# A chain of four conditional layers: mixing matrices multiplied first, and the low-rank down product in two column tiles

**Profile.** One profiled execution on the slowest core, in us unless ns is written; L12 is line 12 of the kernel. 1 busy time (PEld: TensorE's weight loads), 2 busy tenths in 40 slices (PEclk: granted clock), 3 DMA queues, 4 the chain that ended last, 5 costly groups with the idle time before them and its releaser, 6 DMA issues.

```text
span 445.2 us, 6313 instructions
## 1 busy us (share of the span) xinstructions
PE 397.3 (89%) x2122; PEld 200.6 (45%) x2122; DVE 300.4 (67%) x651; ACT 175.0 (39%) x295; POOL 156.1 (35%) x175
## 2 busy tenths in 40 slices
PE   0035889899999999999999999999999999999993
PEld 0012444334654455544654465445554464446442
DVE  6737889984778476965696468838685669653521
ACT  0063535233454354436344445434543543352411
POOL 3382853372006520454025600761055303300402
PEclk9996989899999999999999999999999999999999
DMA  7880100031004010311013100401030102200101
GB/s 175 199 210 3 51 2 1 1 112 49 0 2 136 23 47 0 105 52 50 0 35 118 53 0 0 149 21 35 0 129 28 49 0 77 78 0 0 49 0 47
DMA packets 25475, 23.22 MB, mean 52 GB/s; under 512 B 18360, under 2 KB 20664, under 8 KB 25464
## 3 DMA queue, kind: packets, MB, share of 16 engines
q0 software_dynamic: 6688, 18.10, 12.5%
q10 hardware_dynamic: 16064, 1.44, 2.7%
q1 hardware_dynamic: 2712, 3.54, 2.4%
HBM read 18.88 MB, written 4.19 MB: 52 GB/s over the span
## 4 chain that ended last, share of the span: by engine, by line
PE 71%; DVE 14%; ACTq 6%; issue 4%; ACT 2%; DVEq 1%; POOL 1%
PE bank L394 20%; PE bank L396 20%; PE bank L395 20%; ACTq L592 4%; PE bank L538 4%; PE bank L492 3%; PE bank L494 2%; DVE hf L863 2%; DVE diag L737 1%; DVE hs L723 1%; PE bank L477 1%; DVE wgu L724 1%; DVE bgu_blk L724 1%; DVE diag L723 1%; DVE x2f L783 1%
## 5 line engine op out<-in xcount | busy, mean ns | idle before, releaser
L394 PE MATMUL bank<-x2s,wgu 128*128 128x512 f16 x256 | 97.8, 382 | 2.3 <-DVE hf L863 2.0
L395 PE MATMUL bank<-x2s,wgu 128*128 128x512 f16 x256 | 97.7, 382 | 0.0
L396 PE MATMUL bank<-x2s,wgu 128*128 128x512 f16 x256 | 97.5, 381 | 0.0
L664 ACT ACTIVATE silu<-bank 128x512 f32<-128x512 f32 x64 | 38.1, 595 | 110.7 <-PE bank L492 110.5
L863 DVE SCALAR_TENSOR_TENSOR hf<-bank,silu 128x512 f32<-128x512 f32 x64 | 44.1, 688 | 43.0 <-ACT silu L664 31.9
L366 POOL COPY rows_b_blk<-rows_b 128x1 uint32 (+1 forms) x7 | 3.8, 547 | 147.6 <-issue 147.6
L338 POOL DMA_INDIRECT out_x<-y,rows_out x31 | 33.4, 1078 | 58.3 <-ACT y L585 44.8
L394 PE MATMUL bank<-hs,wdd 128*128 128x512 f16 x128 | 48.6, 380 | 1.0 <-DVE x2f L783 0.9
L395 PE MATMUL bank<-hs,wdd 128*128 128x512 f16 x128 | 48.5, 379 | 0.0
L396 PE MATMUL bank<-hs,wdd 128*128 128x512 f16 x128 | 48.5, 379 | 0.0
L585 ACT ACTIVATE hs<-hf 128x512 f16<-128x512 f32 x64 | 39.9, 624 | 13.8 <-DVE hf L863 13.3
(11 more groups left out here) (200 smaller groups left out, 699.8 us busy)
## 6 DMA issues: line engine op xcount, KB each, us to landing
wgu_raw<-in_L_cond_Wg SPq DMA_DIRECT2D x2, 512.0 KB, 6.9
wgu_raw<-in_L_cond_Wu SPq DMA_DIRECT2D x2, 512.0 KB, 10.6
wd_raw<-in_L_cond_Wd SPq DMA_DIRECT2D x1, 1024.0 KB, 12.0
ad_raw<-in_L_cond_Ad ACTq DMA_DIRECT2D x8, 64.0 KB, 4.7
out_x<-y,rows_out POOLq DMA_INDIRECT x31, 2.4
got<-in_L_cond_weights,rows_blk POOLq DMA_INDIRECT x28
x<-in_x,rows_blk POOLq DMA_INDIRECT x28, 2.7
y<-in_L_cond_W ACTq DMA_DIRECT2D x1, 256.0 KB, 3.5
```

Of the source, the lines that this page charges most:

```text
L394: nc.tensor.matmul(ps, whi, vhi, start=start, stop=False)
L395: nc.tensor.matmul(ps, wlo, vhi, start=False, stop=False)
L396: return nc.tensor.matmul(ps, whi, vlo, start=False, stop=stop)
L664: nc.scalar.activation(silu[:, m % 2], gate_ps[m % 2][:], ACT.Silu, scale=INV).then_inc(silu_done, 1)
```

**Starting point.**

| | before |
|---|---|
| median of 3 runs | 447.6 us (447.1 to 447.66) |
| profiled execution, its own time | 447.31 us |
| its span in the profile | 445.2 us |
| TensorE busy | 397.3 us, 89% of the span |
| VectorE busy | 300.4 us, 67% |
| ScalarE busy | 175.0 us, 39% |
| GpSimd busy | 156.1 us, 35% |
| mean granted TensorE clock | 0.983 |
| chain that ended last | TensorE 71%, VectorE 14%, ScalarE's queue 6% |

**Task.**

```python
# x: (128 batches, 32 channels C, 256 features T); every _cond_ layer picks its weights by an index per batch
x = x + einsum('bct,bcd->bdt', x, W0[i0])                 # L0: one 32x32 matrix per batch, 200 to pick from
x = x + einsum('bct,bcd->bdt', x, W1[i1]) + bias[i1]      # L1: one 32x32 matrix per batch, 8 to pick from
def lora_linear(x, W, A, B, i):                           # base product and a rank-16 product picked per batch
    return x @ W + (x @ A[i]) @ B[i]
gate = lora_linear(x, Wg, Ag, Bg, i1)                     # L2: 256 -> 1024
up   = lora_linear(x, Wu, Au, Bu, i1)                     # L2: 256 -> 1024
x = x + lora_linear(silu(gate) * up, Wd, Ad, Bd, i1)      # L2: 1024 -> 256
x = x + x @ W3.T + (x @ A3[i3].T) @ B3[i3].T * s[i3]      # L3: 256 -> 256
```

**Patch.** Four things change. (1) The two mixing matrices of a batch are multiplied first: GpSimd loads W1 as block-diagonal 128x128 tables, VectorE transposes the gathered W0, three matmuls multiply W0 + I by the W1 + I of both slots (`matrix_product`), VectorE picks the right slot and quarter with masks (`mix_f`), and one mixing of x remains (`mix`, after chunk 6). (2) The low-rank down product has its 128 output rows in two halves of 64: the hi part of h writes the first, the lo part the second, with float32 sums joined later by VectorE (`zd_parts`). It stands after seven eighths of the first half of the down projection. (3) z of block j+1 is computed inside block j's down projection. (4) The loads of the down adapters and of the last layer's tables are issued by SyncE instead of ScalarE; the lo parts of the down and last-layer weights are made by VectorE instead of GpSimd; the raw weights share memory with later blocks of `x2f`.

```diff
-            def mix0(b, fill=0):
-                pe.wait_ge(s_diag, 4 * (b + 1))
-                for g in range(GRP):
...
-                    last = three(pair_ps[g // 2][:, (g % 2) * T:(g % 2 + 1) * T], diag0[:, 0, g, :],
-                                 diag0[:, 1, g, :], x0s[:, 0, g, :], x0s[:, 1, g, :], True, True)
...
+            def matrix_product(b):
+                pe.wait_ge(s_w0lo, b + 1)
+                pe.wait_ge(s_w1sel, 2 * (b + 1))
+                three(zb_ps[:, 0:SLOTS * P], w0s[:, 0], w0s[:, 1], w1_sel[:, 0].rearrange("p s e -> p (s e)"),
+                      w1_sel[:, 1].rearrange("p s e -> p (s e)"), True, True).then_inc(pe_m, 1)
+            def mix(b):
+                pe.wait_ge(s_mixlo, b + 1)
+                pe.wait_ge(x0lo_done, 2 * (b + 1))
                 for k in range(KT):
                     cut = slice(k * P, (k + 1) * P)
                     for g in range(GRP):
-                        last = three(pair_ps[k][:, g * P:(g + 1) * P], x1s[:, 0, g, cut], x1s[:, 1, g, cut],
-                                     diag1[:, 0, g, :], diag1[:, 1, g, :], True, True)
+                        last = three(pair_ps[k][:, g * P:(g + 1) * P], x0s[:, 0, g, cut], x0s[:, 1, g, cut],
+                                     diag[:, 0, g, :], diag[:, 1, g, :], True, True)
...
+            def low_rank_down(j):
+                pe.wait_ge(s_dblk, 4 * (j + 1))
+                pe.wait_ge(hlo_done, 8 * (j + 1))
+                pe.wait_ge(zf_done, j + 1)
+                for m in range(MF):
+                    for h in range(2):
+                        half_rows = slice(2 * h * Q, 2 * (h + 1) * Q)
+                        last = nc.tensor.matmul(za_ps[half_rows],
+                                                add_blk[:, m, 2 * h:2 * h + 2].rearrange("p q s r -> p (q s r)"),
+                                                hs[:, h, m], start=m == 0, stop=m == MF - 1)
+                last.then_inc(pe_zd, 1)
...
+                down(j, 0, range(MF - 1))
+                low_rank_down(j)
+                down(j, 0, [MF - 1])
+                down(j, 1, range(5))
+                pe.wait_ge(zdhi_done, 2 * (j + 1))
+                pe.wait_ge(zdlo_done, 2 * (j + 1))
+                pe.wait_ge(s_bdlo, j + 1)
+                back_down(0)
+                if not last_block:
+                    low_rank_up(j + 1)
+                down(j, 1, range(5, MF))
+                back_down(1)
...
-            for n in range(NAD):
-                act.dma_start(ad_raw[:, n], ad_v[n]).then_inc(s_w["ad"], 16)
...
+            for n in range(NAD):
+                sp.dma_start(ad_raw[:, n], ad_v[n]).then_inc(s_w["ad"], 16)
```

More of the change, by code:

```diff
@@ L153, in build @@
         got0 = sb("got0", [P, GRP, C])
[L154 to L158, removed]
+        w0t = sb("w0t", [P, BPG, C])
+        w0e = sb("w0e", [P, BPG, C])
+        w0s = sb("w0s", [P, 2, P], f16)
+        w1s = sb("w1s", [P, NAD, 2, P], f16)
+        w1_sel = sb("w1_sel", [P, 2, SLOTS, P], f16)
+        identw = sb("identw", [P, P])
+        own_quad = sb("own_quad", [P, BPG])
+        sel_p, sel_s = (sb(n, [P, NBLK, GRP, BPG]) for n in ("sel_p", "sel_s"))
+        mix_s, mixf = (sb(n, [P, GRP, BPG, C]) for n in ("mix_s", "mixf"))
+        diag = sb("diag", [P, 2, GRP, P], f16)
         x0s = sb("x0s", [P, 2, GRP, T], f16)
-        x1s = sb("x1s", [P, 2, GRP, T], f16)
         bias_p, bias_s, bias_blk = (sb(n, [P, BPB, C]) for n in ("bias_p", "bias_s", "bias_blk"))
-        x2f = sb("x2f", [P, KT, NT])
         x2s = sb("x2s", [P, 2, KT, BLK], f16)
@@ L186, in build @@
         s_w = {k: sem(f"{k}_loaded") for k in ("agu", "wgu0", "wgu1", "wd", "ad", "st3")}
-        s_iota, s_rows, s_rowsblk, s_got, s_diag = (sem(n) for n in (
-            "iota_done", "rows_done", "rows_blk_done", "rows_gathered", "diag_built"))
+        s_iota, s_rows, s_rowsblk, s_got = (sem(n) for n in (
+            "iota_done", "rows_done", "rows_blk_done", "rows_gathered"))
         s_zero, s_chain = sem("constants_written"), sem("vector_chain")
@@ L206, in build @@
         s_ready = sem("gather_may_start")
[L207 to L210, removed]
+        pe_x2, pe_z, pe_gate, pe_up, pe_zd, pe_d, pe_z3, pe_y = (sem(n) for n in (
+            "pe_x2", "pe_z", "pe_gate", "pe_up", "pe_zd", "pe_down", "pe_z3", "pe_y"))
+        x0hi_done, x0lo_done = sem("x0hi_done"), sem("x0lo_done")
         x2f_done, x2hi_done, x2lo_done = sem("x2f_done"), sem("x2hi_done"), sem("x2lo_done")
@@ L279, in _ @@
                              x[bass.ds(batch_number(0, q), 1)].rearrange("o c t -> (o c) t")).then_inc(s_x0sp, 16)
+            sp.dma_start(w3_raw, w3.rearrange("(o p) i -> p o i", p=P)).then_inc(s_w["st3"], 16)
+            sp.dma_start(a3_raw, a3.rearrange("n r i -> (n r) i")).then_inc(s_w["st3"], 16)
+            for k in range(KT):
+                sp.dma_start(bm_raw[:, k], bm[:, k * P:(k + 1) * P, :].rearrange("n p r -> p n r")
+                             ).then_inc(s_w["st3"], 16)
+            for n in range(NAD):
+                sp.dma_start(ad_raw[:, n], ad_v[n]).then_inc(s_w["ad"], 16)
             batches = [batch_number(1, q) for q in range(BPG)]
@@ L309, in _ @@
             nc.gpsimd.tensor_copy(vals[:], icolf[:].unsqueeze(2).to_broadcast([P, 4, P])).then_inc(s_vals, 1)
+            pool.wait_ge(s_zero, 2 + NAD)
+            for q in range(BPG):
+                pool.dma_start(w1_diag[q * C:(q + 1) * C, :, q * C:(q + 1) * C], w1.rearrange("n c d -> c n d")
+                               ).then_inc(s_w1, 16)
             def gather(got, table, rows_of, done):
@@ L340, in scatter_y, with next_gathers @@
                         in_=y[:, g, :], in_offset=None).then_inc(s_y, 16)
[L342 to L353, removed]
+            def next_gathers(j):
+                pool.wait_ge(s_w0t, j + 1)
                 pool.wait_ge(x0lo_done, 2 * (j + 1))
@@ L468, in stage3_last, with low_rank_up @@
                     back3(bank[g][:, 0:T], g).then_inc(pe_y, 1)
[L470 to L473, removed]
+            def low_rank_up(b):
+                pe.wait_ge(s_ablk, 2 * (b + 1))
                 for k in range(KT):
-                    pe.wait_ge(x2lo_done, 2 * j + k + 1)
+                    pe.wait_ge(x2lo_done, 2 * b + k + 1)
                     for h in range(2):
@@ L479, in body, with down, back_down @@
                 last.then_inc(pe_z, 1)
+            def low_rank_down(j):
[9 more added lines that the diff above has]
+                last.then_inc(pe_zd, 1)
+            def down(j, c, ms):
+                for m in ms:
+                    if c == 0:
+                        pe.wait_ge(hlo_done, 8 * j + m + 1)
+                    three(pair_ps[c][:], wdd[:, 0, m, c * P:(c + 1) * P], wdd[:, 1, m, c * P:(c + 1) * P],
+                          hs[:, 0, m], hs[:, 1, m], m == 0, False)
+            def back_down(c):
+                nc.tensor.matmul(pair_ps[c][:], bd_blk[:, c * P:(c + 1) * P], zds[:], start=False, stop=True
+                                 ).then_inc(pe_d, 1)
+            def body(j, first, last_block):
                 def dense(m):
@@ L523, in body @@
                         out3(j - 1)
-                    if m == 5 and not last_block:
+                    if m == 4 and not last_block:
+                        if first:
+                            pe.wait_ge(s_t3f, 1)
+                        else:
+                            pe.wait_ge(z3f_done, j)
+                        matrix_product(j + 1)
+                    if m == 6 and not last_block:
                         if first:
@@ L528, in body @@
                             pe.wait_ge(y_done, 2 * j)
-                        mix0(j + 1)
-                if not last_block:
-                    mix1(j + 1)
+                        mix(j + 1)
                 if first:
[L533 to L540, removed]
+                    pe.wait_ge(s_wdlo, 1)
                 if last_block:
@@ L568, in _ @@
             pe.wait_ge(s_lo, N_A)
[L569 to L572, removed]
+            keep_warm(10)
+            matrix_product(0)
+            keep_warm(12)
+            mix(0)
             keep_warm(7)
+            low_rank_up(0)
             body(0, True, False)
-            pe.wait_ge(s_lo_pool, 3)
+            pe.wait_ge(s_st3lo, 2)
             with pe.Fori(1, NBLK - 1) as j:
@@ L607, in x0_hi, with w0_hi, mix_hi @@
                     half(x0s[:, 0, 2 * h:2 * h + 2, :], x0[:, 2 * h:2 * h + 2, :]).then_inc(x0hi_done, 1)
[L609 to L612, removed]
-                         ).then_inc(x1hi_done, 1)
+            def w0_hi(b):
+                act.wait_ge(s_w0e, b + 1)
+                if not (isinstance(b, int) and b == 0):
+                    act.wait_ge(pe_m, b)
+                half(w0s[:, 0], w0e[:].rearrange("p q c -> p (q c)")).then_inc(s_w0hi, 1)
+            def mix_hi(b):
+                act.wait_ge(s_mixf, b + 1)
+                half(diag[:, 0], mixf[:].rearrange("p g q c -> p g (q c)")).then_inc(s_mixhi, 1)
```

(185 more changed lines are left out.)

96 lines of the change are left out of this document (37 added, 59 removed).

**Outcome.** New time over old: 0.9682, so faster.

| | after |
|---|---|
| median of 4 runs | 434.41 us (432.94 to 435.05) |
| ratio to the kernel before | 0.9682, 95% interval 0.9654 to 0.971 |
| profiled execution's span | 431.1 us |
| TensorE busy | 376.0 us, 87% |
| VectorE busy | 288.8 us, 67% |

A forecast was written before the change was run, and what follows sets the result against it. TensorE was taken as the bound from about 100 us. From 447.6 us, mixing (5.9), the low-rank down product (12) and the start (10) gave 419.7; with 1 us back for stalls, 421 us, range 411 to 436.

The forecast's parts named there:

- The first mixing product: Mixing in six saturated blocks: three 256-column matmuls replace twelve, 1.31 to 0.33 us, saving 0.98 us each, 5.9 us.
- The low-rank down product in two halves: Down projection's low-rank product: neighbouring half-width matmuls overlap, some 3.45 to about 1.9 us, saving 12 us over eight blocks.
- the largest doubt: Low-rank down product: whether two half-width neighbours run side by side; no row of the kernel before showed such a pair overlapping.
- The start: Setup and first block: loads moved to SyncE let conversions begin sooner; 8 us earlier and 2 us less inside, 10 us.
- the two operations on 32 partitions: First block, VectorE: they took 5.81 us beside GpSimd's conversion of the down weights, which the change removes.
- as had been feared: Start: adapter loads land late, near 45 us, just before ScalarE wants them; in the slower case they stall block one 10 us.
- 1 us back for new short stalls around the down product: Down product: allowance of 1 us for new short stalls, taking the sum from 419.7 to 421 us.
- work that merely moves is free: Blocks 1 to 7: only TensorE time counts, so VectorE and ScalarE work that is just moved costs nothing.
- the three savings: Whole kernel: mixing 5.9 us, low-rank down product 12 us, start and first block 10 us.
- The way to 468 us: Slower case: half-width matmuls do not overlap, costing 2 us more a block, and late loads stall block one; slower 0.03.

**Why the prediction was right, and where it was off.**

The forecast was 421 us with a range of 411 to 436, and the kernel took 434.41 us against 447.43 before. It was right that the kernel gets faster, and the range held the time, but at its upper edge: the change brought 13 us, not 26. The range held it in part by luck: a loss of 17 us that the forecast did not see was partly made up by some 4 us more savings than were counted.

The main cause of the measured outcome: the start and the first block became 11.5 us shorter (the first low-rank down product starts 7.0 us earlier, although it now stands 4.5 us of matmuls later in its block), while in the seven blocks after it nearly everything saved on TensorE, 2.7 us a block, was given back, because ScalarE in its program now converts the next block's gathered tables before the masked low-rank result `zds`. It idles 5.73 us for the gather (in one traced block) with the input of `zds` ready for the last 1.3 us of that, converts the tables for 2 us, and TensorE then loses 2.4 us a block, 16.6 us in all. With this order alone put back, the kernel took 415.03 us instead of 434.41 (its span is 18.1 us shorter). With this order alone put into the kernel before, that became 2.3% slower, 458.01 us.

Point by point:

- The first mixing product was to fall from 1.31 to 0.33 us a block. The trace shows three matmuls 0.11 us apart in its place: right. No run undid it; its worth is read from the trace and the account by block below.
- The low-rank down product in two halves was to save 1.5 us a block, 12 us in all, if neighbours overlap; that was called the largest doubt. They do. Sixteen half-width matmuls take 1.85 us of the stream, full ones 3.45. With this part alone undone (in the kernel with ScalarE's order put back) a block took 1.50 us longer and the kernel 427.63 instead of 415.03 us, 12.6 us more. The Trainium skill, "TensorE: Matmul & The Clock Gate", Part 3, says that matmuls with M (the number of weight columns) below 128 can run at the same time in one array, and gives a measured 2.38 times for three column tiles. Our trace agrees for two tiles of 64 columns, with 3.45 / 1.85 = 1.86 times.
- The start was to be 8 us earlier and the first block 2 us shorter, 10 us. Measured: the first product of the low-rank path (z) came 8.4 us earlier (39.62 against 48.05), and the first block, without the mixing saving of 0.98 us, gave about 2 us more. The size was right, its reason only in part: with the loads alone moved back to ScalarE's queue the first z product came at 43.5 us, so the moved loads carry 3.9 of the 8.4 us. Inside the first block the two operations on 32 partitions took VectorE 2.47 us instead of 5.81, as forecast, and the first product out of z, towards the gate, came 6.45 us after z instead of 9.75. The rest of that block gained nothing, with a new wait of TensorE for VectorE of 4.5 us in it. From that product out of z to the low-rank down product the mean granted clock was 0.95 where it had been 0.88; no run separates the clock's part. The adapter loads did not come too late for ScalarE, as had been feared: they were issued by 28.5 us, landed within 5.6 us of their issue, and ScalarE took them up at 44.57 without a wait.
- The step that failed is the allowance for new stalls, "1 us back for new short stalls around the down product", together with the premise that VectorE and ScalarE work that merely moves is free while TensorE is the bound. The place was right and the size was not: 16.6 us was lost there, by work of ScalarE that had merely moved. The forecast did not look at what stands ahead of the conversion of `zds` in ScalarE's own order. The whole edit moves `b_hi(j + 1)`, the conversion of the tables, above the wait for `zdf_done`; neither the list of four changes nor the lines printed of the diff show this. In the trace of the kernel before ScalarE converted `zds` at 236.33 and the tables only at 237.41, right after the gather had landed:

```profile
236.33 0.63 ACT L585 ACTIVATE zds<-zdf 128x512 f16<-128x512 f32 x1 [1.39 <-DVE zdf L915]
237.41 2.00 ACT L585 ACTIVATE bgu_blk<-bgu_got 128x1024 f16<-128x1024 f32 x2 [0.45 <-DMA bd_got<-in_L_cond_Bd,rows_b_blk]
...
239.43 0.38 PE L553 MATMUL bank<-zds,bd_blk 128*128 128x512 f16 x1
```

Swapped, the conversion of `zds` could not have started before about 239.4 (237.41 + 2.00), when TensorE wanted the finished result at 239.43. These rows gave a stall of over 1 us a block (ScalarE's 0.63 us and VectorE's 0.68 us still to come) before any run.

The account by block closes. From one low-rank down product to the next it took 47.60 us before (230.57 to 278.17) and 47.45 us after (222.46 to 269.91). Mixing gives -0.98 and the half-width product -1.60. A wait of 0.2 us behind the old product is gone. Against this stand +2.40 before the small product that wants `zds`, +0.13 in the last layer and +0.09 at entering the half-width form: together -0.16, and measured -0.15. So computing z earlier, inside the down projection, was worth nothing in such a block. Without the stall the whole change is worth more than forecast: with ScalarE's order put back the span is 32.2 us shorter than before, where the three savings were put at 27.9. The larger surpluses are the short waits behind the old product (2.4 us in all) and the first block, 1.5 us above its 10. The way to 468 us by half-width matmuls that do not overlap did not occur.

**What to carry to other kernels.**

When a diff reorders two conversions on a helper engine, look in the trace for when the input of the one put first lands, and compare with when the bound engine wants the other; an instruction that waits for a gather blocks all that stands behind it in the same program. Read the whole diff for such moves: "work that merely moves is free" holds only as long as nothing the bound engine wants stands behind it. Where the saving of a saturated engine does not show in the time per block, look for a new wait on it: the total here hid 32 us of savings and 18 of loss. Put work whose input is already there ahead of work that waits for a transfer. The same question can be asked of VectorE here: its last step before the small product that wants `zds`, the float32 sum, uses nothing of ScalarE's but stands behind a step that waits for ScalarE. Moved ahead of it, it would by estimate have cut some 0.7 us (its time in the trace) from each of the seven stalls; this was not tried.

**What the runs showed of the hardware.**

- Going into a run of half-width matmuls costs a little: the first of them starts 0.31 us after the full one before it (269.60 to 269.91) where 0.22 is the rule, and the sixteen take 1.85 us where eight pairs of 0.22 would be 1.72. The Trainium skill, "TensorEngine Tiling (Array Packing)", Key Properties, says that changing the tiling mode drains TensorE. The trace shows 0.09 us more at the way in and 0.13 us more up to the next full matmul, which fits; that it is a drain is not shown here. The full-width form in the same place was entered after 0.22 us and took 3.45.
- The same eight loads (64 KB each) held ScalarE's queue for 17.88 us when issued at 3.64 us, beside the big weight loads, and SyncE's for 6.84 us when issued at 21.66 us. Put back on ScalarE's queue at 3.65 us in the changed kernel they held it for 19.05 us. What makes the difference, the time or the queue, was not separated.
- A wait in the view of waits can understate its cost: 15.5 us was named, where the gaps from start to start are 16.6 us too long, since the view counts from the modelled end of the matmul before; 18.1 us of span came back when the wait was removed.
